# Two layers of a graph network on one core: clears in small pieces, a last lot of four groups read on two queues, and the last normalised rows on VectorE

## Chip, core and metric

The kernel runs on one core of a Trainium2 chip. The metric is the device time of one execution in microseconds (us). A core has TensorE (PE), VectorE (DVE), ScalarE (ACT), GpSimd (POOL) and SyncE (SP, which here only issues transfers), and 16 DMA engines that they share.

## What is computed

There are N = 3125 nodes with 128 features and E = 53125 directed edges (src, dst), sorted by dst, the loops included. Cut to what matters:

```python
h = relu(layernorm(x))
side = segment_sum(edge_weight[:, None] * h[dst], src, N)     # first layer: sums over src
x = x + (h + 3 * side) / 4
h = relu(layernorm(x))
m = h[src] + edge_attr                                         # second layer: softmax over dst
ex = exp(m - segment_max(m, dst, N)[dst])
agg = segment_sum(m * ex / segment_sum(ex, dst, N)[dst], dst, N)
x = x + relu(agg @ mlp_w.T + mlp_b) * scale + h
```

## The kernel before, in words

The edges are cut into G = 104 groups of 512 (`GROUP`), each held as 128 partitions by four lanes. The nodes are 25 blocks (`NBLK`) of 125; seven chunks (`CHUNKS`) hold four blocks each, the last one block.

**First phase, the messages of layer one.** The edges come sorted by dst, but their messages are summed by src. The kernel therefore sorts them through memory. For each group, in the order `ORDER`, SyncE loads a window of 64 rows of h (`hwin`), TensorE spreads them onto the 512 edges (line 1014, eight matmul instructions), ScalarE multiplies by the edge weight into one of eight slots of `msg` (line 770, four instructions), and GpSimd scatters the slot with four indirect transfers of 128 rows into `sorted_table` (line 676). ScalarE may only refill a slot once the scatter eight groups earlier has landed.

`sorted_table` is divided into lots (`LOTS`: classes of eight groups, partitions, rows for each partition, and the least number of places that are certain to be filled). A lot has partitions x rows places for each block of nodes. Before, seven lots hold 8, 16, 24, 24, 16, 8 and 8 groups. The places above the least number are filled with zeros first (`clear_lot`, line 743): ScalarE issues one transfer for a whole lot, lot 0 before the loop, lots 1 to 6 in steps 2, 8, 12, 16, 20 and 24. Their source is a part of the tile `m`. GpSimd waits for `cleared[q]` before it scatters into lot q.

When a lot's groups have all been scattered, SyncE reads it back in units of up to eight rows for each partition into a ring of six (`load_unit`, line 515; a unit waits for the sum of the unit six before it). Reads are issued in SyncE's own order, between window loads, `AHEAD` = 4 steps behind the step that uses them, while SyncE itself runs up to eight groups ahead of TensorE. VectorE compares the row numbers with the node numbers (a pick, line 1273), and TensorE multiplies picks by rows into `ps_sum` (line 963); VectorE adds a chunk's sums to `xs` (`add_side`, line 1286). `SPANS` says in which steps of the loop a lot's units are summed; TensorE and VectorE each run through a fixed program of `STEPS` steps, so that a unit that is late holds all groups behind it. In the steps up to 103 groups are handled too; later steps have units only.

**The bridge.** After the loop the last lot is read, seven units. VectorE picks units 0, 2, 4 and 6, GpSimd units 1, 3 and 5 (line 687) once its scatters are done; GpSimd also waits for the sum of the unit three before. For each chunk VectorE adds the sums and takes the statistics (lines 1188 and 1191), ScalarE the deviation (line 716), VectorE scale and shift (lines 1196 and 1198, in program order after the next chunk's statistics), and ScalarE writes `hs`, four rows of blocks at 0.48 us each (line 725). SyncE writes two parts for each chunk to `h2_table` (line 556).

**Second phase.** When `h2_table` is complete GpSimd gathers the rows of h for each group with four indirect transfers (line 697), and VectorE, TensorE and ScalarE run the softmax over segments as a pipeline over the groups, then the product with `mlp_w` and the output. The change touches nothing of this loop but what it starts from.

Of the kernel before, what the change touches and what calls it, by code (L numbers as in the profile page):

```python
# [50 lines left out]
LOTS = ((1, 114, 2, 100), (2, 112, 4, 224), (3, 120, 5, 376), (3, 120, 5, 376), (2, 112, 4, 224), (1, 114, 2, 100),  # L51
        (1, 114, 2, 100))
# [3 lines left out]
CLEARERS = 32  # L56
ZERO_CUTS = 8
# [7 lines left out]
def gnn_kernel(nc, x, src, dst, edge_attr, edge_weight, mlp_w, mlp_b, scale, out):  # L65
# [24 lines left out]
    assert PER_CLASS * CLASSES == G and PER_CLASS % BATCH == 0 and sum(a for a, _, _, _ in LOTS) == CLASSES  # L90
# [4 lines left out]
    LOT_END = [PER_CLASS * sum(a for a, _, _, _ in LOTS[:q + 1]) for q in range(len(LOTS))]  # L95
# [44 lines left out]
    def spare_places(q):  # L140

        return bass.AP(sorted_table.tensor, (LOT_AT[q] + LOT_LEAST[q]) * ROW,
                       [[CLEAR_ROWS[q] * ROW, CLEARERS], [LOT_ROOM[q] * ROW, NBLK], [1, CLEAR_ROWS[q] * ROW]])

# [7 lines left out]
    with ExitStack() as ctx:  # L152
# [104 lines left out]
        zeros = m[:, :, :, :].rearrange("p s j c -> p (s j c)")[:, 0:ZEROS]  # L257
# [28 lines left out]
        part_told = sem("part_told")  # L286
# [12 lines left out]
        src_real = sem("src_real")  # L299
        dst_real = sem("dst_real")  # L300
        rel_done = sem("rel_done")
        same_done = sem("same_done")
# [149 lines left out]

        LOADS = (3, 2 + LANES, 2 + LANES)
# [26 lines left out]
        def _(sp):  # L480
# [26 lines left out]
            def load_unit(u):  # L507
                q, c, some = UNITS[u]
                if u == FIRST_OF[q]:
                    for s in range(SLOTS):  # L510
                        sp.wait_ge(scattered[s], 16 * LANES * len(range(s, LOT_END[q], SLOTS)))
                    sp.wait_ge(cleared[q], 16)
                if u >= RING:
                    sp.wait_ge(unit_summed, u - RING + 1)
                sp.dma_start(ring[0:LOT_PARTS[q], u % RING, 0:len(some) * LOT_ROWS[q], :]
                             .rearrange("p (b r) c -> p b (r c)", b=len(some)),
                             sorted_rows(q, some)).then_inc(ring_loaded[u % RING], 16)

            for n in range(STEPS + AHEAD):
# [24 lines left out]
                if n in range(5 * SLOTS, 6 * SLOTS):  # L544
                    if n == 5 * SLOTS:
                        sp.wait_ge(pad_cleared, 16)
                        for q in range(len(LOTS)):
                            sp.wait_ge(cleared[q], 16)
# [57 lines left out]
        def _(pool):  # L606
            nc.gpsimd.iota(part_col[:, :], pattern=[[1, 1]], base=0, channel_multiplier=1,
                           allow_small_or_imprecise_dtypes=True).then_inc(part_told, 1)
# [60 lines left out]
            for n in range(G):  # L669
# [3 lines left out]
                if n == 0 or lot_of(n) != lot_of(n - 1):  # L673
                    pool.wait_ge(cleared[lot_of(n)], 16)
# [35 lines left out]
        def _(act):  # L710
            def normalize(turn, done, left):
# [8 lines left out]
                for c, ch in enumerate(CHUNKS):  # L720
                    if c + 1 < NCH:
                        deviation(c + 1)
                    act.wait_ge(shift_done, turn * NCH + c + 1)
# [16 lines left out]
            CLEAR_STEPS = (2, 8, 12, 16, 20, 24)  # L740

            def clear_lot(q):
                act.dma_start(spare_places(q), zeros[0:CLEARERS, 0:CLEAR_ROWS[q] * ROW]
                             .rearrange("p (a c) -> p a c", a=1).to_broadcast([CLEARERS, NBLK, CLEAR_ROWS[q] * ROW])) \
                  .then_inc(cleared[q], 16)

            act.wait_ge(zeroed, 1)
            clear_lot(0)
# [891 lines left out]
```

## Time and profile before

| what | value |
|---|---|
| median of 3 executions | 1172.0 us (1167.26 to 1172.07) |
| profiled execution | 1171.4 us, its span 1169.6 us |
| mean granted TensorE clock | 0.845 |
| busy: TensorE, VectorE, ScalarE, GpSimd | 948.1, 732.6, 569.0, 832.9 us |
| moved by DMA | 147.83 MB, mean 126 GB/s |

The span is the time from the first to the last instruction; the device time has some 1.8 us more around it. Busy shares are means over both phases, so what a change in one phase is worth has to be read from the stretch itself: who waits there for whom, and what the conveyor of that phase is. The granted clock is a share of TensorE's full speed. The rows are in a section of their own below.

### The profile page before, as it was taken

The numbers are of one execution on the slowest core, as the hardware profiler recorded it, in microseconds if no ns is written. First come the engines' busy times: TensorE is split into PE (matmuls) and PEld (weight loads), VectorE is DVE, ScalarE is ACT, GpSimd is POOL, SyncE is SP. The second block draws the span as 40 slices with busy tenths as digits, with TensorE's granted clock in tenths as the row PEclk, the third lists the DMA queues.
The fourth block names the chain that finished last, engine by engine and source line by source line (L and its number), as shares of the span: only waits on it lengthen the run. The fifth ranks groups of instructions, "written<-read, shape, count | busy, mean of one in ns | idle before, by whom it ended". The sixth has DMA issues, their size and how long they took to land.

```text
span 1169.6 us, 19640 instructions
## 1 busy us (share of the span) xinstructions
PE 948.1 (81%) x5407; PEld 785.7 (67%) x5407; DVE 732.6 (63%) x1150; ACT 569.0 (49%) x1764; POOL 832.9 (71%) x907
## 2 busy tenths in 40 slices
PE   3995699999999999997336878778787788787886
PEld 2764577787888888887335666666666666665665
DVE  8433355544553454676266888788777778778984
ACT  3331123322222222231045777777777777778774
POOL 6777567777777777777447777777777777777750
PEclk9999675766665567898777999999999999999988
DMA  6797855643444355674222433333333333333312
GB/s 198 173 208 200 217 122 144 185 122 99 132 124 121 103 151 168 186 211 157 100 89 80 109 105 107 104 99 105 108 105 108 103 99 105 108 106 97 96 45 57
DMA packets 91254, 147.83 MB, mean 126 GB/s; under 512 B 19240, under 2 KB 46904, under 8 KB 91186
## 3 DMA queue, kind: packets, MB, share of 16 engines
q1 hardware_dynamic: 57810, 73.84, 22.7%
q0 software_dynamic: 26848, 55.60, 16.1%
q10 hardware_dynamic: 6528, 17.60, 7.0%
q8 instruction: 29, 0.48, 0.2%
q14 instruction: 39, 0.32, 0.1%
HBM read 97.12 MB, written 49.84 MB: 126 GB/s over the span
## 4 chain that ended last, share of the span: by engine, by line
POOL 36%; PE 35%; issue 14%; DMA 7%; DVE 4%; ACT 2%; SPq 1%; ACTq 0%; DVEq 0%; POOLq 0%
POOL msg L697 33%; PE ps_sum L963 15%; PE ps_b L1014 11%; DMA ring<-sorted_table 6%; PE ps_cap L934 3%; PE ps_mt L970 3%; POOL sorted_table L676 3%; DVE bank L1295 1%; POOL bank L687 1%; PE ps_sum L960 1%; PE ps_cap L914 1%; DMA sorted_table<-msg,place_t 1%; PE ps_sum L1065 1%; DVE stats L1188 0%; DVE bank L1273 0%
## 5 line engine op out<-in xcount | busy, mean ns | idle before, releaser
L676 POOL DMA_INDIRECT sorted_table<-msg,place_t x416 | 398.5, 958 | 143.5 <-issue 122.9
L697 POOL DMA_INDIRECT msg<-h_table,rows x416 | 398.3, 957 | 138.7 <-issue 125.8
L770 ACT ACTIVATE msg<-ps_b,w_t 128x128 f32<-128x128 f32 x416 | 118.6, 368 | 373.8 <-PE ps_b L1014 369.9
L1065 PEld LDWEIGHTS ps_sum<-bank 128*128 128x128 f32 x1664 | 209.5, 198 | 59.0 <-issue 53.6
L963 PE MATMUL ps_sum<-ring,bank 120*125 120x128 f32 (+2 forms) x1200 | 214.1, 348 | 32.0 <-DVE bank L1273 18.2
L963 PEld LDWEIGHTS ps_sum<-ring,bank 120*125 120x125 f32 (+2 forms) x1200 | 201.1, 257 | 40.6 <-issue 33.1
L1065 PE MATMUL ps_sum<-bank 128*128 128x64 f32 x1664 | 203.3, 277 | 2.9 <-DVE bank L1429 2.9
L1295 DVE TENSOR_SCALAR bank<-ps_mt,part_col 64x512 f32<-64x512 f32 x104 | 77.1, 742 | 201.4 <-PE ps_mt L970 201.4
L1014 PE MATMUL ps_b<-hwin,bank 64*128 64x128 f32 x832 | 171.5, 367 | 13.2 <-DVE bank L1295 12.7
L1014 PEld LDWEIGHTS ps_b<-hwin,bank 64*128 64x128 f32 x832 | 145.8, 261 | 34.3 <-DVE bank L1295 22.2
L1422 DVE TENSOR_TENSOR_SCAN bank<-ps_cap,bank 128x511 f32<-128x511 f32 x104 | 133.2, 1281 | 3.7
L1445 DVE TENSOR_TENSOR m<-m,msg 128x512 f32<-128x512 f32 x104 | 72.5, 697 | 98.0 <-DMA msg<-h_table,rows 98.0
L1418 DVE TENSOR_TENSOR_SCAN bank<-ps_cap,bank 128x512 f32<-128x512 f32 x104 | 132.7, 1276 | 0.4
L1273 DVE TENSOR_TENSOR bank<-ps_mt,ring 120x625 f32<-120x625 f32 (+4 forms) x94 | 87.5, 943 | 58.7 <-DMA ring<-sorted_table 57.7
L1043 PE MATMUL ps_cap<-cap_g,identb 104*128 104x512 bf16 x104 | 42.1, 404 | 99.2 <-DVE bank L1422 99.0
L1053 PE MATMUL ps_b<-m,minus 128*128 128x512 f32 x208 | 117.2, 648 | 0.0
L800 ACT ACTIVATE far<-iota_w,rel_minus 128x64 f32<-128x64 f32 x416 | 110.6, 342 | 0.0
L1043 PEld LDWEIGHTS ps_cap<-cap_g,identb 104*128 (+1 forms) x104 | 10.1, 97 | 121.1 <-issue 95.9
L793 ACT COPY bank<-ps_mt 128x512 f32<-128x512 f32 x104 | 61.1, 588 | 57.8 <-PE ps_mt L1075 57.3
L1075 PE MATMUL ps_mt<-ident,m 128*128 128x128 f32 x416 | 64.4, 278 | 17.9 <-DVE m L1445 17.7
L1429 DVE TENSOR_TENSOR bank<-m,ps_b 128x512 f32<-128x512 f32 x104 | 69.5, 668 | 10.0 <-ACT ps_b L840 9.1
L1051 PEld LDWEIGHTS ps_b<-ident,bank 128*128 128x128 f32 x416 | 67.7, 205 | 4.8 <-issue 1.9
(156 smaller groups left out, 1005.3 us busy)
## 6 DMA issues: line engine op xcount, KB each, us to landing
m<-in_edge_attr_dram SPq DMA_DIRECT2D x103, 256.0 KB, 2.7
ring<-sorted_table SPq DMA_DIRECT2D x50, 309.4 KB
sorted_table<-m ACTq DMA_DIRECT2D x4, 2887.5 KB, 19.8
ring<-sorted_table SPq DMA_DIRECT2D x24, 462.0 KB
ring<-sorted_table SPq DMA_DIRECT2D x18, 470.2 KB
sorted_table<-msg,place_t POOLq DMA_INDIRECT x416
msg<-h_table,rows POOLq DMA_INDIRECT x416
sorted_table<-m ACTq DMA_DIRECT2D x3, 1650.0 KB, 12.8
```

The costliest lines, as they stand in the source:

```text
L676: nc.gpsimd.indirect_dma_start(sorted_table[:, :], bass.IndirectOffsetOnAxis(ap=place_t[:, n, j:j + 1], axis=0), msg[:, s, j, :], None).th ...
L697: nc.gpsimd.indirect_dma_start(gathered[:, g % LANDING, j, :], None, h2_table[:, :], bass.IndirectOffsetOnAxis(ap=rows[:, g, j:j + 1], axi ...
L770: copied = nc.scalar.activation(msg[:, s, j, 0:D], ps_b[:, b, j, :], ACT.Copy, scale=w_t[:, g, j:j + 1])
L800: nc.scalar.activation(far[:, j, :], iota_w[:, :], ACT.Abs, bias=rel_minus[:, bass.ds(g, 1), j:j + 1].rearrange("p a j -> p (a j)")) \
L963: mm = pe.matmul(ps_sum[0:NP_, k % 2, at:at + D], picks[0:of, t, i * wide + r, :], ring[0:of, u % RING, i * wide + r, 0:D], start=(r == 0 ...
L1014: mm = pe.matmul(ps_b[:, b, j, :], here[:, b, j, :], hwin[:, s, :], start=True, stop=True)
L1053: pe.matmul(ps_b[:, b, :, :].rearrange("p j c -> p (j c)"), minus[:, :], m[:, (k - 2) % SLOTS, :, :].rearrange("p j c -> p (j c)"), start= ...
L1065: mm = pe.matmul(ps_sum[:, b, q * WINDOW:(q + 1) * WINDOW], ec[:, b, q, j, :], oh[:, b, j, :], start=(j == 0), stop=(j == LANES - 1))
L1273: nc.vector.tensor_tensor(picks[0:of, u % PICKS, 0:wide, :], nodes[0:of, :].rearrange("p (a n) -> p a n", a=1) .to_broadcast([of, wide, NP_]),
L1295: nc.vector.tensor_scalar(here[:, n % 2, :, :], ps_mt[0:WINDOW, 0, :].rearrange("p (e j) -> p j e", j=LANES), part_col[0:WINDOW, 0:1], Non ...
L1418: nc.vector.tensor_tensor_scan(now, ps_cap[:, 0, :], mt[:, b, :], before, ALU.min, ALU.max).then_inc(scan_done, 1)
L1422: nc.vector.tensor_tensor_scan(back, ps_cap[:, 0, GROUP - 1:0:-1], back, mx[:, c, GROUP - 1:GROUP], ALU.min, ALU.max) \
```

## The change

- The last class of eight groups becomes two lots of four groups each, with 80 partitions of two rows (before: 114 of two), so there are eight lots; `LOTS` now counts in batches of four groups. `SPANS` gives lot 4 the steps 96 to 104 (before to 107), lot 5 104 to 108, lot 6 108 to 112, and the loop has one step more.
- Each lot is cleared in five pieces of five blocks. Lot 0's are issued before the loop; those of lot 1 in steps 1 to 5; those of every later lot q in steps from the end of lot q-2 on to two groups before its own first group, for example 8, 10, 13, 16 and 19 for lot 2, 24 to 41 for lot 3, and 96, 96, 96, 97 and 97 for lot 7. The zeros have a tile of their own, and SyncE's wait for all clears at n = 40 is gone.
- The last lot's reads are shared: SyncE issues units 0, 2, 4 and 6, ScalarE units 1, 3 and 5, before it normalises.
- The rows of the last two chunks (five blocks) are normalised by VectorE (`norm_rows`), a multiply-add for each block and one maximum for the chunk.
- Some semaphores are merged (`part_told` into `window_cols`, `src_real` and `dst_real` into `ends_real`, `same_done` into `rel_done`).

```diff
-LOTS = ((1, 114, 2, 100), (2, 112, 4, 224), (3, 120, 5, 376), (3, 120, 5, 376), (2, 112, 4, 224), (1, 114, 2, 100),
-        (1, 114, 2, 100))
+LOTS = ((2, 114, 2, 100), (4, 112, 4, 224), (6, 120, 5, 376), (6, 120, 5, 376), (4, 112, 4, 224), (2, 114, 2, 100),
+        (1, 80, 2, 32), (1, 80, 2, 32))
+ACT_CHUNKS = 5
...
+    PIECES = [(a, a + 5) for a in range(0, NBLK, 5)]
+    CLEAR_FROM = [0] + [max(1, LOT_END[q - 2] if q >= 2 else 1) for q in range(1, len(LOTS))]
+    CLEAR_TO = [0] + [LOT_END[q - 1] - 2 for q in range(1, len(LOTS))]
+
+    def clears_at(n):
+        return [(q, piece) for q in range(1, len(LOTS)) for i, piece in enumerate(PIECES)
+                if CLEAR_FROM[q] + i * (CLEAR_TO[q] - CLEAR_FROM[q]) // len(PIECES) == n]
...
-    SPANS = ((16, 28), (32, 52), (56, 78), (80, 96), (96, 107), (107, 111))
+    SPANS = ((16, 28), (32, 52), (56, 78), (80, 96), (96, 104), (104, 108), (108, 112))
...
-        zeros = m[:, :, :, :].rearrange("p s j c -> p (s j c)")[:, 0:ZEROS]
+        zeros = sb("zeros", [WINDOW, ZEROS])[:, :]
...
+        def read_unit(eng, u):
+            q, c, some = UNITS[u]
+            if u == FIRST_OF[q] or q == LAST and u == FIRST_OF[q] + 1:
+                for s in range(SLOTS):
+                    eng.wait_ge(scattered[s], 16 * LANES * len(range(s, LOT_END[q], SLOTS)))
+                eng.wait_ge(cleared[q], 16 * len(PIECES))
+            if u >= RING:
+                eng.wait_ge(unit_summed, u - RING + 1)
+            eng.dma_start(ring[0:LOT_PARTS[q], u % RING, 0:len(some) * LOT_ROWS[q], :]
+                         .rearrange("p (b r) c -> p b (r c)", b=len(some)),
+                         sorted_rows(q, some)).then_inc(ring_loaded[u % RING], 16)
...
-                        for q in range(len(LOTS)):
-                            sp.wait_ge(cleared[q], 16)
...
-            for u in range(FIRST_OF[LAST], len(UNITS)):
+            for u in range(FIRST_OF[LAST], len(UNITS), 2):
                 load_unit(u)
...
-                sp.wait_ge(h2_done, ch[-1] + 1)
+                if c < ACT_CHUNKS:
+                    sp.wait_ge(h2_done, ch[-1] + 1)
+                else:
+                    sp.wait_ge(h_last, NCH + c - ACT_CHUNKS + 1)
...
-                    pool.wait_ge(cleared[lot_of(n)], 16)
+                    pool.wait_ge(cleared[lot_of(n)], 16 * len(PIECES))
...
-            clear_lot(0)
+            for a0, a1 in PIECES:
+                clear_blocks(0, a0, a1)
...
-                if n in CLEAR_STEPS:
-                    clear_lot(1 + CLEAR_STEPS.index(n))
+                for q, (a0, a1) in clears_at(n):
+                    clear_blocks(q, a0, a1)
...
-            normalize(1, h2_done, 0)
+            for u in range(FIRST_OF[LAST] + 1, len(UNITS), 2):
+                read_unit(act, u)
+            normalize(1, h2_done, 0, ACT_CHUNKS)
...
+            def norm_rows(c, ch):
+
+                dve.wait_ge(shift_done, NCH + c + 1)
...
+                for a in ch:
+                    lined = nc.vector.tensor_scalar(hs[:, a, :], xs[0:NP_, a, :], rstd[:, a:a + 1], shift[:, a:a + 1],
+                                                    ALU.mult, ALU.add)
+                lined.then_inc(h_raw, 1)
+                dve.wait_ge(h_raw, NCH + c - ACT_CHUNKS + 1)
+                rows_of = hs[:, ch[0]:ch[-1] + 1, :]
+                nc.vector.tensor_scalar(rows_of, rows_of, 0.0, None, ALU.max).then_inc(h_last, 1)
...
                 if c >= 1:
                     norm_scale(1, c - 1, CHUNKS[c - 1])
+                    if c - 1 >= ACT_CHUNKS:
+                        norm_rows(c - 1, CHUNKS[c - 1])
             norm_scale(1, NCH - 1, CHUNKS[-1])
+            norm_rows(NCH - 1, CHUNKS[-1])
```

## Rows read from the trace of the kernel before

**Rows 1.** The page, chain of work that ended last, shares of the span by line.

```profile
POOL msg L697 33%; PE ps_sum L963 15%; PE ps_b L1014 11%; DMA ring<-sorted_table 6%; PE ps_cap L934 3%; PE ps_mt L970 3%; POOL sorted_table L676 3%; DVE bank L1295 1%; POOL bank L687 1%; PE ps_sum L960 1%; PE ps_cap L914 1%; DMA sorted_table<-msg,place_t 1%; PE ps_sum L1065 1%; DVE stats L1188 0%; DVE bank L1273 0%
```

**Rows 2.** Busy by stretch: PE, PEld, DVE, ACT, POOL, granted clock, DMA share, GB/s.

```profile
151.50:565.30 413.80, 390.54 (x1999) 334.49 (x1997) 212.23 (x339) 105.32 (x413) 314.09 (x328) 0.70 0.51 144
565.30:606.85 41.55, 17.35 (x102) 16.35 (x102) 21.34 (x83) 13.54 (x34) 13.90 (x25) 0.71 0.36 113
606.85:1169.60 562.75, 439.82 (x2876) 353.86 (x2876) 432.44 (x554) 410.38 (x1165) 400.59 (x419) 0.94 0.35 96
```

**Rows 3.** One line's instructions, 676: duration ns min/median/max, first and last start.

```profile
L676 POOL DMA_INDIRECT sorted_table<-msg,place_t x416: 952/958/1092, 30.3 to 564.4; - x139
```

**Rows 4.** Timeline of GpSimd: start, us, what, idle before and its releaser.

```profile
143.72 0.95 POOL L676 DMA_INDIRECT sorted_table<-msg,place_t  x1 [7.58 <-ACT msg L770]
...
151.49 0.96 POOL L676 DMA_INDIRECT sorted_table<-msg,place_t  x1 [3.02 <-ACT msg L770]
```

**Rows 5.** Chain in order of time, 70 to 152 us: start, us, what.

```profile
78.73 21.53 DMA ring<-sorted_table
...
114.97 19.40 DMA ring<-sorted_table
```

**Rows 6.** DMA issues of the page: count, KB each, median us to landing.

```profile
sorted_table<-m ACTq DMA_DIRECT2D x4, 2887.5 KB, 19.8
```

**Rows 7.** Chain in order of time, the bridge.

```profile
564.35 2.29 DMA sorted_table<-msg,place_t
...
570.52 12.55 DMA ring<-sorted_table
...
598.19 0.70 DVE xs L1286
...
602.34 1.55 ACT hs L725 x4
...
605.16 1.43 DMA h_table<-hs
```

**Rows 8.** Timeline of SyncE's queue, reads of the last lot, one of five alike.

```profile
573.90 3.33 SPq L515 DMA_DIRECT2D ring<-sorted_table  x1
```

**Rows 9.** Timeline of GpSimd, its picks of the last lot, one of three.

```profile
589.93 4.62 POOL L687 TENSOR_SCALAR bank<-iota_n,ring 114x125 f32<-114x125 f32 x8 [2.16 <-DMA ring<-sorted_table]
```

**Rows 10.** Groups by line and form, VectorE's picks: busy, mean ns, idle before.

```profile
L1273 DVE TENSOR_TENSOR bank<-ps_mt,ring 112x1000 f32<-112x1000 f32 x24 | 28.3, 1184 | 0.0
...
L1273 DVE TENSOR_TENSOR bank<-ps_mt,ring 114x1000 f32<-114x1000 f32 x15 | 17.9, 1196 | 57.7 <-DMA ring<-sorted_table 57.7
```

**Rows 11.** Timeline of ScalarE, the second deviation of the first normalisation.

```profile
8.01 0.30 ACT L716 ACTIVATE std<-meanvar,eps_col 125x4 f32<-125x4 f32 x1 [2.06 <-DVE meanvar L1191]
```

**Rows 12.** Timeline of TensorE, last units of lot 5 (16 instructions a unit).

```profile
547.59 6.89 PE L963 MATMUL ps_sum<-ring,bank 114*125 114x128 f32 x32 [5.18 <-DVE xs L1286]
555.40 4.20 PE L963 MATMUL ps_sum<-ring,bank 114*125 114x128 f32 x36 [0.91 <-DVE xs L1286]
```

**Rows 13.** Busy by stretch, reads of 112 partitions, then of 114 alone.

```profile
500.00:515.00 15.00, 15.00 (x110) 13.34 (x110) 10.83 (x17) 4.43 (x18) 11.47 (x12) 1.00 0.90 247
...
573.00:581.00 8.00, 3.75 (x16) 3.48 (x16) 2.30 (x3) 0.00 (x0) 4.65 (x8) 0.69 0.41 140
```

**Rows 14.** Timeline of VectorE, one chunk of the bridge and the pick behind it.

```profile
590.23 0.68 DVE L1286 TENSOR_TENSOR xs<-ps_sum,xs 125x512 f32<-125x512 f32 x1
...
592.53 0.40 DVE L1273 TENSOR_TENSOR bank<-ps_mt,ring 114x250 f32<-114x250 f32 x1
```

**Rows 15.** VectorE's operations with one source: timeline, then group by form.

```profile
65.85 0.22 DVE L1333 TENSOR_SCALAR minus<-ident 128x128 f32<-128x128 f32 x1
...
L1234 DVE TENSOR_SCALAR ps_cap<-ps_cap,block_col 100x512 f32<-100x512 f32 x26 | 19.3, 743 | 0.8 <-PE ps_cap L914 0.6
```

**Rows 16.** Line 770 by stretch: ACT busy, four instructions a group, granted clock, DMA.

```profile
151.50:534.00 382.50, 92.35 (x324) 0.68 0.52 145
360.00:420.00 60.00, 11.40 (x40) 0.50 0.40 110
```

More of the change, by code:

```diff
@@ L89, in gnn_kernel @@
     BN = BATCH * NBLK
-    assert PER_CLASS * CLASSES == G and PER_CLASS % BATCH == 0 and sum(a for a, _, _, _ in LOTS) == CLASSES
+    assert PER_CLASS * CLASSES == G and PER_CLASS % BATCH == 0 and sum(a for a, _, _, _ in LOTS) == NB
     LOT_PARTS = [p for _, p, _, _ in LOTS]
@@ L94, in gnn_kernel @@
     LOT_LEAST = [least for _, _, _, least in LOTS]
-    LOT_END = [PER_CLASS * sum(a for a, _, _, _ in LOTS[:q + 1]) for q in range(len(LOTS))]
+    LOT_END = [BATCH * sum(a for a, _, _, _ in LOTS[:q + 1]) for q in range(len(LOTS))]
     LOT_AT = [NBLK * sum(LOT_ROOM[:q]) for q in range(len(LOTS))]
@@ L507, in load_unit @@
             def load_unit(u):
[L508 to L511, printed above, removed]
-                    sp.wait_ge(cleared[q], 16)
[L513 to L517, printed above, removed]
+                read_unit(sp, u)
             for n in range(STEPS + AHEAD):
@@ L710, in _, with normalize @@
         def _(act):
-            def normalize(turn, done, left):
+            def normalize(turn, done, left, chunks=NCH):
                 def deviation(c):
@@ L722, in normalize @@
                         deviation(c + 1)
+                    if c >= chunks:
+                        continue
                     act.wait_ge(shift_done, turn * NCH + c + 1)
@@ L739, in _, with clear_blocks @@
                    .then_inc(lists_loaded, 16)
[L740 to L745, printed above, removed]
+            def clear_blocks(q, a0, a1):
+                act.dma_start(spare_places(q, a0, a1), zeros[0:CLEARERS, 0:CLEAR_ROWS[q] * ROW]
+                             .rearrange("p (a c) -> p a c", a=1)
+                             .to_broadcast([CLEARERS, a1 - a0, CLEAR_ROWS[q] * ROW])).then_inc(cleared[q], 16)
             act.wait_ge(zeroed, 1)
-            clear_lot(0)
+            for a0, a1 in PIECES:
+                clear_blocks(0, a0, a1)
             normalize(0, h_done, 1)
@@ L989, in _ @@
                 if n == 2:
-                    pe.wait_ge(src_real, 1)
+                    pe.wait_ge(ends_real, 2)
                     pe.wait_ge(lists_ready, 1)
@@ L1191, in norm_stats @@
                     nc.vector.bn_aggr(meanvar[:, a, :], stats[:, a, :]).then_inc(aggr_done, 1)
+            def norm_rows(c, ch):
+                dve.wait_ge(shift_done, NCH + c + 1)
+                if c == ACT_CHUNKS:
+                    dve.wait_ge(h_raw, NCH)
+                    dve.wait_ge(h_last, NCH)
+                    dve.wait_ge(short_written, 16 * NCH)
+                    dve.wait_ge(h_written, 16 * NCH)
+                for a in ch:
[5 more added lines that the diff above has]
+                nc.vector.tensor_scalar(rows_of, rows_of, 0.0, None, ALU.max).then_inc(h_last, 1)
             def norm_scale(turn, c, ch):
@@ L1214, in _ @@
             dve.wait_ge(lists_loaded, 16 * 9)
[L1215 to L1217 removed]
+            nc.vector.tensor_copy(dst_f[:, :], dst_g[:, :]).then_inc(ends_real, 1)
+            nc.vector.tensor_copy(src_f[:, :], src_g[:, :]).then_inc(ends_real, 1)
+            dve.wait_ge(ends_real, 2)
             nc.vector.tensor_scalar(block_f[:, :], src_f[:, :], float(-(NP_ // 2)), 1.0 / NP_, ALU.add, ALU.mult) \
@@ L1403, in _ @@
               .then_inc(beyond_ready, 1)
-            dve.wait_ge(h2_done, NBLK)
+            dve.wait_ge(h2_done, CHUNKS[ACT_CHUNKS][0])
+            dve.wait_ge(h_last, 2 * NCH - ACT_CHUNKS)
             nc.vector.tensor_tensor(rs[0:NP_, :, :], xs[0:NP_, :, :], hs[:, :, :], ALU.add).then_inc(r_done, 1)
```

31 lines of the change are left out of this document (12 added, 19 removed).

## The prediction

> **What bounds the kernel now.** I read the page first: its chain of work is shared by GpSimd (line 697, the gathers) and TensorE (lines 963 and 1014) [rows 1]. That is an average over two phases, so the next view was busy time by stretch [rows 2]: scatters until 565.3 us, a bridge of 41.55 us in which the last lot is read, summed and normalised, and gathers with the softmax from 606.85 us on. The change touches the first two and nothing of the third, so its 562.8 us stay.
>
> The scatters: GpSimd issues 416 (104 groups of four), 0.958 us each, the first at 30.3 us and the last at 564.4 us [rows 3]. The next starts about 0.30 us after the last ends, so one costs 1.263 us, a group 5.05 us, and 416 end 525 us after the first began. They took 535. The 10 us between are two holes: GpSimd idles 7.58 and 3.02 us for ScalarE's messages, where 0.30 is the usual gap [rows 4]; 7.28 + 2.72 = 10.0 us. So TensorE is named by the chain, but GpSimd is the conveyor: a gain in this phase is at most 10.0 us, whatever happens to TensorE.
>
> Why the messages were late: the chain of waits before the holes is two reads of lot 0 into the ring, 21.53 us from 78.73 and 19.40 us from 114.97 [rows 5]. VectorE waits for each in its program order at a pick, and TensorE, then ScalarE, behind it. In that time the large clears of lots 2, 3 and 4 are under way, each about 19.8 us from issue to landing [rows 6].
>
> **Bridge, second half of the change.** The last scatter lands at 566.6; the reads of the last lot then arrive one after the other, the last that the chain names 12.55 us after its issue [rows 7]. SyncE is held 3.33 us per issue, because its queue drains one read of 470 KB in 3.4 us [rows 8]. GpSimd makes every second unit's picks in 4.62 us, the last from 589.93 us [rows 9]. All DMA waits of the picks (57.7 us) stand at units with 114 partitions, none at those with 112 [rows 10]. The sixth chunk's sum is added at 598.19, which is 32.9 us after the scatters' end E = 565.3; the first gather starts 8.7 us behind that [rows 7].
>
> **The change, part by part.**
>
> *Clears in 40 pieces.* Lot 0's reads meet three pieces of lot 2 (n = 13, 16, 19), a fifth of a lot each, instead of whole lots on end. I take a fifth of 19.8 us, 4 us, as the most that one piece adds to a read; the tail's undisturbed pace is 3.4 us [rows 8]. A read then takes 4 to 10 us, not 20. To be hidden it may be 15 us late, since SyncE issues it three to four steps ahead. I therefore take both holes as gone: 10.0 us. Bounds: nothing gained if the reads of 114 partitions stay slow for another reason, 10.0 at most. The 33 further issues cost ScalarE about 0.32 us each, 11 us in all, in an engine that waits most of this phase; four of them fall before the first normalisation (1.4 us). There ScalarE waits 2.06 us before its second deviation [rows 11] and VectorE uses the first only after its second chunk, so nothing is lost. Without that cover, 1.4 us. Every lot's last piece is issued three steps or more before the first scatter that waits for it, and ScalarE works ahead of GpSimd by groups, so 15 us cover a piece of 4. Clears grow by one small lot (1650 KB) and spread over the whole phase.
>
> *Zeros of their own, merged semaphores.* The memset has as many columns as before, and the merged counts wait for things long done: nothing. SyncE's wait at n = 40 for all clears had to go, otherwise it would now be a deadlock; its cost before was nothing.
>
> *Lot 5 four steps earlier in the program.* Its reads wait for group 95's scatter, E - 39, as before; its sums ended at 559.6, E - 5.7 [rows 12]. I expect the same. Lot 4 loses three steps (13 units in 8 steps): 3.5 units more at the 1.9 us of the fast level, 7 us out of a lead of several groups: nothing.
>
> *A new lot of four groups before the last.* Seven reads, seven picks, 50 products and seven additions more, 20 us before E at the earliest (group 99). TensorE reaches it at E - 5. A unit of 8 rows costs 3.45 us at the slow of its two levels (1.2 GHz; two units 6.89) and 1.87 at the fast one (2.4 GHz; 2.25 units 4.20) [rows 12]. TensorE was at the fast level when lot 5 ended and now goes on without a pause, so I take 2.1 us with the additions between: 6.25 units, 13 us, end E + 8. At the slow level, 3.75: E + 18.4.
>
> *The last lot, 80 partitions of two rows instead of 114.* Same seven units, 338 KB each instead of 481. Pace of a read: in the tail 140 GB/s at a DMA share of 0.41, in the stretch that reads 112-partition units 247 GB/s at 0.90, scatters included [rows 13]. 
>
> The Trainium skill has the rule for this (DMA: Bandwidth & Descriptors, section "Why a DMA increments its semaphore by 16 and not by 1"): a copy from SyncE or ScalarE runs on the largest number of DMA engines up to 16 that divides its outer dimension, which makes 6 engines for 114 and 16 for 80 and 112. By that rule the trace's share of 0.41 agrees, and a unit would take an estimated 0.9 us. The sum below would be the same, since it is then set by the engines and not by reads.
>
> *Two queues.* ScalarE's three reads need only lot 6's early units and land by E + 6. GpSimd's first pick waits for lot 6's sixth sum, E + 6.7, the next two end at about E + 16 and E + 21: before, the last ended at E + 29.
>
> *So the bridge:* lot 6 summed E + 8, its last addition 0.4, pick of the last lot's first unit 1.2, its sum 1.9: E + 11.5. From there VectorE is the bound: 2.3 us for a chunk's addition, statistics and scale (590.23 to the pick at 592.5) [rows 14], five times, plus picks of 1.2 and 0.35: 13.05. The sixth addition starts at E + 24.6 instead of E + 32.9: 8.3, taken as 8.2. If the lot had been slow throughout: 18.4 + 0.4 + 1.2 + 3.75 + 13.05 = E + 36.8, which is 3.9 us worse than before. If reads and sums cost nothing in lot 6, the first unit is picked at E + 6 and the gain is 10.8.
>
> *VectorE normalises the last five blocks.* From the sixth addition (T): statistics and scales as before until T + 3.3; four rows at 0.22 and one maximum at most 0.74 [rows 15] give T + 5.0; then the last chunk's deviation, which ScalarE still makes after its chunk (T + 4.1, as before), scale and one row: T + 5.95. Before, ScalarE ended at about T + 5.7 and T + 6.1, and SyncE then had four issues to make; now two are made while the last block is worked on. The last landing moves from T + 8.4 to T + 7.8: 0.6 us, bounds 0 and 1.2. What VectorE does after (weights, then the 3.5 us addition for rs) ends some 5 us before the first gathered rows arrive: hidden.
>
> **Sum.** 10.0 + 8.2 + 0.6 = 18.8 us. The profiled execution took 1171.4 us (span 1169.6, 1.8 around it), close to the median 1172.0. 1171.4 - 18.8 = 1152.6 us.
>
> **Rivals.**
> A. *The added lot takes most of the bridge's gain.* TensorE is at its slow level for half or all of lot 6: a mean of 2.8 us per unit ends it at E + 12.6 and gives 3 us instead of 8.2 (1157.8); 3.75 throughout gives 1164.7. For it: lot 5's first pair ran slow after a 5 us pause [rows 12]. Against: there is no pause now.
> B. *The holes stay.* Lot 0 is still read as 114 partitions, and every fifth of a clear may still hold a read for long: 1171.4 - 8.8 = 1162.6. For: in the tail, with no clears, such a read is slow already. Against: 3.4 us there, 20 with the clears. This is the case that the clears don't do what they are said to.
> C. *Both*: holes stay and lot 6 is slow: 1169 to 1175, no difference.
> D. *Slower: TensorE becomes the conveyor.* Without its pauses between 87 and 134 us it may be held at the slow level for the rest. In the stretch 360 to 420 us, granted clock 0.50, ten groups took 60 us, 6.0 each against GpSimd's 5.05 [rows 16]. Over the 76 steps from 28 to 103 that is 72 us late; eight slots cover at most 40. So 32 us of new holes, 1171.4 - 18.8 + 32 = 1185. It decides where the mean step passes 5.05 + 58.8 / 76 = 5.8 us; before it was 382.5 us for 81 groups, 4.7, at a mean clock of 0.68 [rows 16]. A pause that goes gives time back to the lead, and a full lead makes new pauses.
>
> **Chances.** Likeliest case (holes gone, bridge 7 to 11 us shorter, 1149 to 1155) 0.60; A 0.16; B 0.11; C 0.08; D 0.05. The time is that of the first, 1152.6. The range goes from 1148 (bridge at its lower bound, 10.0 + 10.8 + 1.2 = 22 us, and a little) up to 1165, which takes in A and B. A measurement here can tell about 0.5% from no change, 5.9 us: faster is below 1166.1. That is the first case, A and B, 0.87, less 0.01 for a slow A that runs over: 0.86; same 0.09; slower 0.05.
>
> **What would show it.** Scatters: no idle over 1 us before line 676, the last one ending at about 555.3. Reads of lot 0 landing within 10 us. TensorE's sums of lot 6 ending 8 us behind the scatters' end, at about 1.9 us a unit. GpSimd's last pick at E + 21. The first gather at E + 33, against E + 41.5 before: about 588. The rest from there 562.8 us. Wrong if holes remain before line 676, if TensorE is granted less and the messages come late all along, if lot 6's reads or sums run beyond E + 12, or if gathers run slower than 1.25 us each, for which I see no reason.

## The result, and the profile after

The changed kernel takes 1167.2 us (median of 7 executions, 1160.7 to 1170.6) against 1171.9 us (1167.3 to 1173.0): ratio 0.9946 [0.9924, 0.9969]. It is faster, but by 4.7 us (0.5%) and not by 18.8, and the time lies outside the predicted range. Its profiled execution took 1161.2 us, one of the three shortest of the seven; the other four lie at 1167.2 to 1170.6. One thing that differs from execution to execution is the clock in the bridge (experiments 1 and 12).

The span fell from 1169.6 to 1159.5 us. In phases:

| | before | after | moved | predicted |
|---|---|---|---|---|
| start to first scatter | 30.3 | 32.2 | +1.9 | 0 |
| first scatter to scatters' end E | 535.1 | 525.4 | -9.7 | -10.0 |
| bridge, E to first gather | 41.5 | 40.3 | -1.2 | -8.8 |
| gathers | 523.7 | 523.4 | -0.3 | 0 |
| tail | 39.0 | 38.2 | -0.8 | 0 |

Two summaries of GpSimd's indirect transfers: number, ns (min/median/max), first and last start. They answer to [rows 3]; 32.2 to 556.6 is 524.4 us for 416 scatters.

```profile
L687 POOL DMA_INDIRECT sorted_table<-msg,place_t x416: 954/958/1237, 32.2 to 556.6; - x139
L708 POOL DMA_INDIRECT msg<-h_table,rows x416: 942/944/2990, 597.9 to 1121.3; - x139
```

GpSimd's waits (sum, times, longest). Of the 8.6 us for ScalarE's messages, 7.1 lie before the first scatter, as the row from its timeline shows: the two holes of [rows 4] are gone. So is what made them: at lot 0's picks VectorE waited 16.3 us for a read before, the longest of four such waits, and now waits 0.2 us, once. The last two lines are VectorE's timeline at the first such wait, before and after.

```profile
POOL sorted_table L687 <- ACT msg L782: 8.6, 6, 7.1
POOL bank L698 <- PE ps_sum L977: 12.6, 3, 9.2
POOL msg L708 <- DMA h_table<-hs: 13.8, 1, 13.8
...
32.19 1.09 POOL L687 DMA_INDIRECT sorted_table<-msg,place_t  x1 [7.10 <-ACT msg L782]
...
100.28 1.20 DVE L1273 TENSOR_TENSOR bank<-ps_mt,ring 114x1000 f32<-114x1000 f32 x1 [16.27 <-DMA ring<-sorted_table]
...
86.11 1.20 DVE L1303 TENSOR_TENSOR bank<-ps_mt,ring 114x1000 f32<-114x1000 f32 x1 [0.18 <-DMA ring<-sorted_table]
```

The chain of waits at the start. Lot 0's five pieces hold ScalarE from 5.04 to 10.2 us, one issue for up to 1.93 us. It can take its first deviation only at 10.24, and the second right behind it; before, the first was taken at 5.65 and the second at 8.01 [rows 11].

```profile
5.04 0.34 ACTq L754
5.41 0.46 ACTq L754
5.90 1.21 ACTq L754
7.14 1.09 ACTq L754
8.26 1.93 ACTq L754
10.24 0.31 ACT std L727
```

VectorE's picks by shape (count | busy, mean ns | idle before them). Against [rows 10]: 13.6 us of waits are left at 114 partitions, nearly all in lot 5, and the new shape with 80 waits for no read. SyncE's queue, by contrast, issues such a read in 0.31 us, where one with 114 partitions held it 4.61 us while scatters ran ([rows 8] had 3.33 without them).

```profile
L1303 DVE TENSOR_TENSOR bank<-ps_mt,ring 114x1000 f32<-114x1000 f32 x12 | 14.3, 1194 | 13.6 <-DMA ring<-sorted_table 13.6
L1303 DVE TENSOR_TENSOR bank<-ps_mt,ring 80x1000 f32<-80x1000 f32 x9 | 10.4, 1187 | 0.5 <-PE ps_sum L977 0.5
...
530.89 4.61 SPq L468 DMA_DIRECT2D ring<-sorted_table  x1
541.71 0.31 SPq L468 DMA_DIRECT2D ring<-sorted_table  x1
```

The timeline of the bridge (E = 557.6; in brackets idle time and what ended it). The trace counts two matmul instructions for each product: the three groups of 32, 32 and 36 instructions are the 50 products of lot 6, the 100 instructions are those of the last lot.

```profile
554.81 3.73 PE L977 MATMUL ps_sum<-ring,bank 80*125 80x128 f32 x32 [1.54 <-DVE bank L1303]
558.83 3.76 PE L977 MATMUL ps_sum<-ring,bank 80*125 80x128 f32 x32 [0.29 <-DVE xs L1316]
562.80 4.20 PE L977 MATMUL ps_sum<-ring,bank 80*125 80x128 f32 x36 [0.21 <-DVE xs L1316]
566.74 4.65 POOL L698 TENSOR_SCALAR bank<-iota_n,ring 80x125 f32<-80x125 f32 x8 [9.19 <-PE ps_sum L977]
568.73 21.66 PE L977 MATMUL ps_sum<-ring,bank 80*125 80x128 f32 x100 [1.74 <-DVE bank L1303]
579.47 4.62 POOL L698 TENSOR_SCALAR bank<-iota_n,ring 80x125 f32<-80x125 f32 x8 [2.21 <-PE ps_sum L977]
589.58 0.69 DVE L1316 TENSOR_TENSOR xs<-ps_sum,xs 125x512 f32<-125x512 f32 x1 [1.15 <-PE ps_sum L977]
```

And the same by stretch: length, busy time of TensorE, its weight loads, VectorE, ScalarE and GpSimd, granted clock, DMA share, GB/s.

```profile
549.00:567.10 18.10, 15.88 (x136) 15.14 (x136) 13.15 (x19) 0.00 (x0) 7.06 (x8) 1.00 0.71 185
568.70:579.00 10.30, 10.27 (x48) 10.30 (x49) 5.91 (x22) 1.32 (x4) 7.32 (x13) 0.50 0.23 53
579.00:590.40 11.40, 11.40 (x54) 11.10 (x53) 7.93 (x37) 6.60 (x18) 4.62 (x8) 0.50 0.24 68
```

Lot 6 ran at 2.4 GHz (clock 1.00) and its sums ended at 567.0, E + 9.4. Then the granted clock is 0.50, 1.2 GHz, and TensorE is busy without a gap for 21.66 us, 3.47 us a unit. It is the bound where VectorE was expected to be; VectorE is busy 7.9 of the last 11.4 us. GpSimd waits for TensorE, not for a read. The sixth addition starts at 589.58, E + 32.0; the forecast was E + 24.6, and before it was E + 32.9 [rows 7].

### The profile page after: what moved, and what is told of

It is laid out like the page before. It is cut to its first block, busy times and chain, and to the rows that moved or that the text cites. A ratio compares the mean times of both kernels' runs of the same rounds, so it can differ in the third digit from the quotient of the medians.

```text
span 1159.5 us, 19925 instructions
## 1 busy us (share of the span) xinstructions
PE 958.8 (83%) x5505; PEld 797.9 (69%) x5505; DVE 744.2 (64%) x1174; ACT 568.9 (49%) x1759; POOL 833.1 (72%) x907
## 4 chain that ended last, share of the span: by engine, by line
POOL 40%; PE 28%; issue 16%; DVE 6%; DMA 4%; ACT 3%; ACTq 1%; DVEq 0%; SPq 0%; POOLq 0%
POOL msg L708 29%; POOL sorted_table L687 12%; PE ps_sum L977 10%; PE ps_b L1028 8%; DMA ring<-sorted_table 3%; PE ps_cap L948 3%; PE ps_mt L984 2%; DVE bank L1325 1%; PE ps_sum L1079 1%; ACT far L814 1%; DVE bank L1303 1%; PE ps_sum L974 1%; DMA sorted_table<-msg,place_t 1%; PE ps_b L1067 1%; ACT bank L851 1%
## 5 line engine op out<-in xcount | busy, mean ns | idle before, releaser
L977 PE MATMUL ps_sum<-ring,bank 120*125 120x128 f32 (+3 forms) x1300 | 231.2, 349 | 30.6 <-DVE bank L1303 20.1
L977 PEld LDWEIGHTS ps_sum<-ring,bank 120*125 120x125 f32 (+3 forms) x1300 | 218.0, 258 | 39.5 <-issue 27.5
L1028 PE MATMUL ps_b<-hwin,bank 64*128 64x128 f32 x832 | 168.4, 362 | 13.4 <-DVE bank L1325 12.5
L1028 PEld LDWEIGHTS ps_b<-hwin,bank 64*128 64x128 f32 x832 | 143.0, 256 | 34.1 <-DVE bank L1325 20.9
L1303 DVE TENSOR_TENSOR bank<-ps_mt,ring 120x625 f32<-120x625 f32 (+6 forms) x101 | 94.9, 952 | 34.2 <-DMA ring<-sorted_table 32.4
L1067 PE MATMUL ps_b<-m,minus 128*128 128x512 f32 x208 | 114.4, 633 | 0.0
L1057 PEld LDWEIGHTS ps_cap<-cap_g,identb 104*128 (+1 forms) x104 | 10.2, 98 | 123.6 <-issue 101.4
```

Of the source, the lines that this page charges most:

```text
L977: mm = pe.matmul(ps_sum[0:NP_, k % 2, at:at + D], picks[0:of, t, i * wide + r, :], ring[0:of, u % RING, i * wide + r, 0:D], start=(r == 0 ...
L1028: mm = pe.matmul(ps_b[:, b, j, :], here[:, b, j, :], hwin[:, s, :], start=True, stop=True)
L1067: pe.matmul(ps_b[:, b, :, :].rearrange("p j c -> p (j c)"), minus[:, :], m[:, (k - 2) % SLOTS, :, :].rearrange("p j c -> p (j c)"), start= ...
L1303: nc.vector.tensor_tensor(picks[0:of, u % PICKS, 0:wide, :], nodes[0:of, :].rearrange("p (a n) -> p a n", a=1) .to_broadcast([of, wide, NP_]),
```

## The experiments

Each is timed against the kernel before on the same chip. The phase of the gathers, whose code is the same in all of them, takes 523 to 532 us from profile to profile, so times of different chips compare by ratio, and phases by themselves. "Bridge" is E to first gather. The diffs are cut to the lines that matter.

**1. The changed kernel once more** (a comment differs), as the base for the others.

> The changed kernel unaltered, once more. Its seven executions so far lie between 1160.7 and 1170.6 us, three of them within 1 us of 1161 and four from 1167 up. Theory T (clock): what varies is the clock that TensorE is granted; in a long execution TensorE falls behind the scatters in lot 3 or 4 and GpSimd gets new holes of 5 to 10 us in all, while the bridge is about 40 us in every one. Rival R (bridge): scatters always end at about 557 us and the bridge varies between 40 and 47 us. Either way the median is 1161 to 1168 and the times are spread by more than 5 us.

Measured 1171.7 us (1163.5 to 1181.6, 11 executions), ratio 0.9947 [0.9916, 0.9977]. First scatter 31.9, scatters 525.4 us, bridge 39.3. The spread was expected, the median was expected lower. In the profiled execution there are none of theory T's new holes. Again lot 6 at 2.4 GHz, and then the last lot at 1.2:

```profile
561.50 4.19 PE L977 MATMUL ps_sum<-ring,bank 80*125 80x128 f32 x36 [0.21 <-DVE xs L1316]
567.44 21.67 PE L977 MATMUL ps_sum<-ring,bank 80*125 80x128 f32 x100 [1.74 <-DVE bank L1303]
...
550.00:560.00 10.00, 8.17 (x73) 7.81 (x72) 8.47 (x11) 0.00 (x0) 5.74 (x6) 1.00 0.65 169
570.00:580.00 10.00, 10.00 (x49) 10.00 (x49) 7.11 (x31) 2.21 (x6) 6.54 (x13) 0.50 0.09 23
```

**2. The clears alone**: the kernel before, with each lot cleared in five pieces at the new steps from zeros of their own; lots, queues and normalisation as before.

```diff
-                if n in CLEAR_STEPS:
-                    clear_lot(1 + CLEAR_STEPS.index(n))
+                for q, (a0, a1) in clears_at(n):
+                    clear_blocks(q, a0, a1)
```

> The kernel before with the clears alone changed: 35 pieces, zeros of their own, seven lots and the bridge as before. Theory (what the two traces show): the holes of 10.0 us go, the start is 1.9 us later because ScalarE's queue is held by the first five pieces, the bridge stays 41.5: about 1163.5, scatters ending near 557.5. Rival: the holes went in the changed kernel because the lots and steps changed; then this one still has holes and takes 1170 or more.

Measured 1166.7 us (1165.3 to 1169.5), 0.992 [0.9899, 0.9941]. Scatters 525.3 us, first scatter at 32.8, bridge 40.6. The clears bring all that the whole change brings, and their 6 executions lie within 4 us of each other where the 11 of the changed kernel spread by 18. The rest of the change is worth nothing or costs.

**3. Whole clears in the changed kernel**, at the old steps, the eighth lot's at 28.

```diff
-    PIECES = [(a, a + 5) for a in range(0, NBLK, 5)]
+    PIECES = [(0, NBLK)]
+    CLEAR_STEPS = (2, 8, 12, 16, 20, 24, 28)
```

> The changed kernel with whole-lot clears at the old steps (2, 8, 12, 16, 20, 24, and 28 for the eighth lot). Theory: the holes near 140 us come back (5 to 10 us), the start is at 30.3 again, and the bridge is 40 to 41 us: 1167 to 1171. Rival (the spread clears collide with the reads of lots 2 to 4, so that early clears are better there): TensorE keeps a larger lead in lots 3 and 4 and the time is equal to or below the changed kernel's.

Measured 1180.4 us (1172.4 to 1186.3), 1.0035 [1.0009, 1.0061]: slower than the kernel before. The holes are back (20.3 us of waits for messages, scatters 535.5), and the bridge is 48.0 us at clock 0.50, where 40 to 41 was expected: so a slow bridge does not need the pieces. The waits of GpSimd:

```profile
POOL sorted_table L687 <- ACT msg L782: 20.3, 12, 7.6
```

**4. Lot 0 cleared in one transfer**, all other lots in pieces.

```diff
-            for a0, a1 in PIECES:
-                clear_blocks(0, a0, a1)
+            clear_blocks(0, 0, NBLK)
```

> The changed kernel with lot 0 cleared in one transfer, all other lots in pieces. Theory: ScalarE's queue is held 0.34 us instead of 5.2 us before the first deviation, the first scatter is at 30.3 us instead of 32.2, and everything behind it moves by 1.9 us: 1.9 us faster than the changed kernel. Rival: the first scatter is late for another reason (the zeros' own tile); then it stays at 32.2.

Measured 1171.2 us, 0.9954 [0.9927, 0.998]; one execution of 2790 us stays unexplained. The first scatter is at 30.4 instead of 31.9. So the five issues cost 1.5 us at the start in these two profiles (experiment 11 has another start); in the time of the whole kernel this can't be told from experiment 1.

**5. The lots alone**: SyncE issues all reads of the last lot and ScalarE normalises all blocks.

```diff
-ACT_CHUNKS = 5
+ACT_CHUNKS = 7
...
-            for u in range(FIRST_OF[LAST] + 1, len(UNITS), 2):
-                read_unit(act, u)
```

> The changed kernel with two parts undone: all seven last reads on SyncE's queue, and ScalarE normalises all rows. Clears in pieces and the eighth lot stay. Theory T (the eighth lot costs TensorE 50 products that it makes at 3.47 us a unit when it is granted half clock): this one is like the changed kernel, 0 to 2 us above it, with the same spread of 10 us and more between executions, and 4 to 6 us above the kernel with the clears alone. Rival (ScalarE's reads or VectorE's rows are what costs): it equals the kernel with the clears alone, 0.992 of the kernel before.

Measured 1168.3 us (1166.5 to 1174.7), 0.9899 [0.9881, 0.9917], better than the changed kernel's 0.9947 and 0.9951 on other chips. That is not what theory T said (0 to 2 us above the changed kernel), but what the rival said (0.992, as with the clears alone). So two queues and VectorE's rows together may cost some 0.5% beside the eighth lot; what the record has on each of them stands further down, and it does not add up to that much. The profile, of the longest execution (1174.7), has clock 0.50 through the whole bridge, 48.5 us, as long as any with VectorE's rows and two queues: the slow bridge comes without them. With 6 executions here, it is open whether the better median is a smaller share of slow bridges by chance or by the edit.

From the sixth addition to the first gather it takes 8.68 us, the changed kernel 8.31; but the first gather itself takes 1.86 us here and 2.99 there. The lines are the timeline of VectorE's addition for `rs` and of the first gather, in experiment 5 and then in the changed kernel:

```profile
603.30 3.49 DVE L1436 TENSOR_TENSOR rs<-xs,hs 125x3200 f32<-125x3200 f32 x1 [0.47 <-ACT hs L738]
605.88 1.86 POOL L708 DMA_INDIRECT msg<-h_table,rows  x1 [14.16 <-DMA h_table<-hs]
...
596.43 3.49 DVE L1439 TENSOR_TENSOR rs<-xs,hs 125x3200 f32<-125x3200 f32 x1
597.89 2.99 POOL L708 DMA_INDIRECT msg<-h_table,rows  x1 [13.79 <-DMA h_table<-hs]
```

**6. One last lot of eight groups, 114 partitions**, with the `SPANS` of the kernel before; all else as changed (two queues, VectorE's rows).

```diff
-        (1, 80, 2, 32), (1, 80, 2, 32))
+        (2, 114, 2, 100))
```

> The changed kernel with the last eight groups as one lot of 114 partitions of two rows, and the old steps for lots 4 and 5. Clears in pieces, two queues and VectorE's rows stay. Theory T: no sums of an extra lot stand before the last one, the spread between executions falls to about 4 us, as with the clears alone. The two queues do not speed a read of 114 partitions if it runs on 6 DMA engines whichever queue issues it: reads still land 3.4 us apart, the bridge is 39 to 41 us, about 0.991. If two queues double the pace of such reads, the bridge is 34 to 36 us and the ratio 0.987.

Measured 1171.0 us (1169.5 to 1173.2), 0.9921 [0.9907, 0.9935]. Bridge 40.9 us, against 40.6 with one queue (experiment 2). GpSimd still waits for each of its reads:

```profile
570.30 4.67 POOL L698 TENSOR_SCALAR bank<-iota_n,ring 114x125 f32<-114x125 f32 x8 [11.36 <-DMA ring<-sorted_table]
576.94 4.64 POOL L698 TENSOR_SCALAR bank<-iota_n,ring 114x125 f32<-114x125 f32 x8 [1.97 <-DMA ring<-sorted_table]
583.47 4.64 POOL L698 TENSOR_SCALAR bank<-iota_n,ring 114x125 f32<-114x125 f32 x8 [1.88 <-DMA ring<-sorted_table]
```

**7. The same with 112 partitions.**

```diff
-        (2, 114, 2, 100))
+        (2, 112, 2, 96))
```

> As the kernel with one last lot, but that lot has 112 partitions (least number 96, the same clears of four rows). By the explanation that 112 divides by 16 and 114 does not, its reads land 1.8 us apart or less; then GpSimd's picks (3 x 4.65 us from 6 us behind the scatters) and TensorE's sums (6 x 3.5 us at half clock) are the bound: the sixth addition 25 to 29 us behind the scatters instead of 33, the bridge 33 to 37 us, ratio 0.984 to 0.988. If the partition count is nothing, it equals the lot of 114.

Measured 1163.2 us (1160.5 to 1166.0), 0.9845 [0.983, 0.9859]; bridge 34.2. Two partitions fewer take 6.8 us off the bridge of experiment 6, more than the eighth lot of 80 partitions did. Two picks of GpSimd now follow without a wait, and 64 matmul instructions (32 products) run in 9.92 us:

```profile
566.08 9.34 POOL L698 TENSOR_SCALAR bank<-iota_n,ring 112x125 f32<-112x125 f32 x16 [7.03 <-DMA ring<-sorted_table]
570.89 9.92 PE L977 MATMUL ps_sum<-ring,bank 112*125 112x128 f32 x64 [0.28 <-POOL bank L698]
```

**8. The kernel before with 112 for 114 partitions** in lots 0, 5 and 6; clears whole, one queue.

```diff
-(1, 114, 2, 100)
+(1, 112, 2, 96)
```

> The kernel before with 112 partitions (least number 96) in place of 114 in lots 0, 5 and 6, nothing else: whole clears, one queue. If reads of 114 are slow because they use few DMA engines, lot 0's reads beside the large clears take well under 20 us, the holes of 10 us shrink or go without any change to the clears, and the bridge falls by 4 to 8 us: 1154 to 1165 on a chip where the kernel before takes 1172, 0.985 to 0.994. If the clears' size alone made the holes, they stay and only the bridge moves: 0.993 to 0.997.

Measured 1163.1 us (1159.3 to 1168.6), 0.9846 [0.9826, 0.9867]. Bridge 34.5 us, with one queue as short as with two (34.2). Scatters 530.6: the holes shrink from 10.0 to about 4 us, but lot 0's reads beside the large clears still take 19.48 and 14.99 us (chain of waits; timeline):

```profile
79.47 19.48 DMA ring<-sorted_table
...
113.78 14.99 DMA ring<-sorted_table
...
138.48 0.96 POOL L676 DMA_INDIRECT sorted_table<-msg,place_t  x1 [1.77 <-ACT msg L770]
146.25 0.96 POOL L676 DMA_INDIRECT sorted_table<-msg,place_t  x1 [3.01 <-ACT msg L770]
```

**9. Last two lots as 128 partitions of one row**: half the products, 25 for each lot and 50 before.

```diff
-        (1, 80, 2, 32), (1, 80, 2, 32))
+        (1, 128, 1, 32), (1, 128, 1, 32))
```

> The changed kernel with the last two lots of four groups laid out as 128 partitions of one row instead of 80 of two; all else unaltered. It halves the products, picks and GpSimd's compares of both lots. Theory T (the eighth lot costs through TensorE's sums, 3.47 us a unit at half clock): units cost 1.75 us at most, lot 6 is summed before the scatters end plus 4 us even at half clock, the bridge is 27 to 33 us, the spread between executions falls to 5 us, ratio 0.980 to 0.985. Rival (the wait for four more groups' reads, not the sums, holds the last lot): the bridge stays near 40 us.

Measured 1156.3 us (1152.0 to 1160.2), 0.9799 [0.9778, 0.982], with experiment 11 the fastest of all; bridge 27.7. Lot 6's last products end at 560.6, 3.2 us behind E (557.4), and GpSimd's first picks wait for a read again, not for TensorE. In the last lot VectorE's six chunk additions stand at 8.0 to 19.4 us behind E, 2.3 us apart on average, which is the pace that the prediction gave VectorE. The edit halves the picks, the compares and the size of a read along with the products, so it does not tell which of them matters; but the granted clock is 0.73 on average over this bridge, and TensorE waits between units.

```profile
558.21 2.41 PE L977 MATMUL ps_sum<-ring,bank 128*125 128x128 f32 x18 [0.57 <-DVE xs L1316]
562.95 4.82 POOL L698 TENSOR_SCALAR bank<-iota_n,ring 128x125 f32<-128x125 f32 x8 [5.55 <-DMA ring<-sorted_table]
585.12 2.94 POOL L708 DMA_INDIRECT msg<-h_table,rows  x1 [14.63 <-DMA h_table<-hs]
```

**10. The changed kernel with 112 partitions in lots 0 and 5.**

```diff
-(2, 114, 2, 100)
+(2, 112, 2, 96)
```

> The changed kernel with 112 partitions (least number 96) in place of 114 in lots 0 and 5; the last two lots as they are, 80 of two rows. Lot 5's reads then land 2 us apart instead of 4, and lot 5 and lot 6 are read, picked and summed up to 8 us earlier. If reads of lot 5 set when lot 6 is summed: bridge 33 to 36 us where lot 6 is summed at full clock, 43 at half. If only TensorE's rate counts, the gain is 0 to 2 us. Ratio 0.985 to 0.992.

Measured 1169.1 us (1165.4 to 1173.1), 0.9904 [0.9881, 0.9927]; scatters 525.2, bridge 38.9. Lot 6 is read early enough to start 13 us before E, and both lots then run at clock 0.50:

```profile
543.82 21.18 PE L977 MATMUL ps_sum<-ring,bank 80*125 80x128 f32 x100 [1.78 <-DVE bank L1303]
566.57 21.67 PE L977 MATMUL ps_sum<-ring,bank 80*125 80x128 f32 x100 [1.58 <-DVE bank L1303]
```

Lot 6 ends at E + 8.2 (E = 556.8), as if it had been late and fast, and the last lot takes its 21.7 us: hence neither of the bridges expected for early reads (33 to 36 us at full clock, 43 at half). Against experiment 12 on the same chip (0.9951) it may be a little faster; the intervals touch.

**11. All together**: the diffs of experiments 4, 9 and 10 in one kernel.

> The changed kernel with three edits: lot 0 cleared in one transfer, 112 partitions in lots 0 and 5, the last two lots as 128 partitions of one row. By the theory the parts add: start 1.9 us earlier, lots 5 and 6 out of the way before the scatters end, bridge 25 to 31 us, ratio 0.977 to 0.983, the fastest of all kernels run.

Measured 1157.4 us (1156.8 to 1163.1), 0.9816 [0.9793, 0.9839], the same as experiment 9. The parts don't add up, and the trace shows where. The bridge is the same, 27.8: lot 6 is now done 5.5 us before E, but the last lot's first products start 5.9 us behind E, against 5.8 in experiment 9, since in both they wait for the last lot's first read. And the first scatter came at 32.2, not at 30.4: ahead of the second statistics one VectorE instruction, 0.16 us long in experiment 4, lasts 2.33 us, as long as GpSimd's copy beside it (timeline of the two engines):

```profile
6.83 2.35 POOL L654 COPY batches<-identb 104x2600 bf16<-104x2600 bf16 x1
6.86 2.33 DVE L1193 TENSOR_TENSOR block_col<-part_col,block_col 128x1 f32<-128x1 f32 x1
```

In experiment 4 that instruction started at 6.54, before the copy; and in the kernel before, another of VectorE's, started at 8.07 within the copy, lasts 1.12 us and ends at 9.19 with it. So the start seems to hang on a few tenths of a microsecond in the order of two engines, and the 1.5 us of experiment 4 is not sure to come. No run moved the copy to test it.

**12. The changed kernel a third time**, on the chip of experiments 9 to 11.

> The changed kernel unaltered, as the measure for the three others on the same chip. Theory T: executions in two groups, one with a bridge of 39 to 40 us and one of about 48; the median is 0.990 to 0.996 of the kernel before.

Measured 1173.9 us (1166.6 to 1178.4, 12 executions), 0.9951 [0.9926, 0.9976]. This profile, of the same program as experiment 1, fell on an execution (1171.6 us) with clock 0.50 from lot 6 on. Bridge 47.5 us, 8.2 more than in experiment 1 on another chip, whose profiled execution took 1166.3 us; scatters and gathers are 2.8 us longer, the start is 0.5 and the tail 5.1 us shorter (35.0 against 40.1), so that 5.3 us are left in the span (1169.8 against 1164.5). This is experiment 1's rival R: the scatters end as always and the bridge varies. TensorE and GpSimd in its bridge:

```profile
554.35 20.42 PE L977 MATMUL ps_sum<-ring,bank 80*125 80x128 f32 x100 [1.54 <-DVE bank L1303]
574.11 4.67 POOL L698 TENSOR_SCALAR bank<-iota_n,ring 80x125 f32<-80x125 f32 x8 [16.05 <-PE ps_sum L977]
576.35 21.66 PE L977 MATMUL ps_sum<-ring,bank 80*125 80x128 f32 x100 [1.58 <-DVE bank L1303]
...
560.00:570.00 10.00, 10.00 (x49) 10.00 (x48) 4.60 (x6) 0.00 (x0) 0.00 (x0) 0.50 0.37 101
```

## Why the prediction was wrong

**Clears in pieces: right.** 9.7 us of the 10.0 came, in every kernel with pieces (scatters 525.2 to 526.7 us) and in none without (530.6 to 535.5). The reason held in the main: experiment 8 leaves the clears whole and mends the partitions, and reads still take 15 to 19 us beside them. But its holes shrink from 10.0 to about 4 us, so the 114 partitions had a part in them too. Rival B is out, and with it C. The first reads of lots 2 and 3, of 120 partitions, are now late instead (18.8 us of VectorE's waits at those picks, at 280 and 401 us; none for a read before), but the scatters never wait for it.

**"So nothing is lost" at the start: wrong, by 1.9 us.** I took an issue as 0.32 us and set four against a pause of 2.06 us. The five in a row took 5.15 us together, up to 1.93 us for one, and all five stand ahead of the first deviation, not only in the pause before the second. The first scatter came 1.9 us later (1.5 by experiments 1 and 4), more than the 1.4 that I gave as the price without cover.

**Reads of 80 partitions, SyncE no longer held: right**, as far as the trace shows it (issue 0.31 us, no wait at a pick). 112 partitions show the pace directly: in experiment 8 VectorE starts the first two of its picks, two units apart, at 566.47 and 569.49, both on a read, 1.5 us a unit of two rows against 3.4 [rows 8]. The rule on how many engines a copy gets (the Trainium skill, DMA: Bandwidth & Descriptors, section "Why a DMA increments its semaphore by 16 and not by 1") agrees with this pace, and with the 6.8 us of bridge between 114 and 112 in experiments 6 and 7, with everything else equal.

**Lot 6 at E + 8: right in some executions** (E + 9.4 in the profile and about E + 8.4 in experiment 1), **not in all**: in experiment 12 it is at E + 16.7, where rival A had E + 18.4.

**"From there VectorE is the bound": this is the step that failed.** The 13.05 us took TensorE at 2.4 GHz for the last lot, 1.9 us a unit. In the profiles of the changed kernel its last lot ran at 1.2 GHz throughout, 3.47 us a unit, whatever lot 6 had. From lot 6's end to the sixth addition that makes 22.6 us (567.0 to 589.6), where I had 16.6 (8 to 24.6); with lot 6's 1.4 us of delay that is the 7.4 us between E + 24.6 and E + 32.0. I had written the slow level as a rival for lot 6 and let the last lot go free in both cases, though it has as many products. The slow variant of A came to E + 36.8; experiment 12 has E + 39.1. [Rows 13] had a sign of it: 16 instructions, a unit of the last lot, in 3.75 us. Where the products were halved (experiment 9), the additions did follow at the 2.3 us that I gave VectorE, against 3.4 here. So the change put fifty products more behind the scatters' last groups, to make reads short that 112 partitions already make short, and TensorE became the bound of the bridge. Where lot 6 is at 2.4 GHz too this gives 1 to 2 us of bridge, where it isn't it costs 6. Both occur in executions of this one program, on two chips. That is the likeliest reason why the median gained only 4.7 us while the profiled execution gained 10.2, but it isn't shown for each: only three executions of it were profiled, and none of those at 1176 to 1181 us, which 8 us of bridge alone don't explain.

**Two queues: nothing to be seen.** The sum had no term of its own for them, only earlier reads. Experiments 6 and 2, 7 and 8 differ by 0.4 and 0.3 us of bridge, though also in VectorE's rows, and the last two in the clears. The Trainium skill says as much (DMA: Bandwidth & Descriptors, section "Issuing engines are not separate DMA queues"): transfers of different engines run on the same 16 DMA engines, and only issue time is saved.

**VectorE's rows: 0.35 us instead of 0.6, and less than nothing in the end.** The first gather starts 8.3 us behind the sixth addition instead of 8.7, but takes 2.94 to 3.04 us in every kernel with VectorE's rows and 1.86 to 1.89 in every one with ScalarE's (before, experiments 2, 5 and 8). In all 14 profiles it ends 0.94 to 0.96 us after VectorE's addition for `rs` ends, and a usual gather takes 0.94. The prediction called that addition hidden; by these rows the gather waits for it, and VectorE's own rows push it back: it starts 6.85 us behind the sixth chunk's addition instead of 6.10. To the end of the first gather it is then 11.3 us with VectorE's rows and 10.5 with ScalarE's, so this part costs 0.75 us. The order was read from the profiles; no run moved the addition by itself.

**Rival D: out.** Behind the first scatter no hole is left: GpSimd's waits for messages sum to 1.5 us in five pieces.

**Summed:** start +1.9, scatters -9.7, bridge -1.2, gathers and tail -1.1: -10.1 in the span. Predicted -18.8; 7.6 of the difference is the bridge. What stays open is why the granted clock falls at the last lot, and why it falls before lot 6 in some executions of the same program. TensorE had been 88% busy between 549 and 567 us and had paused 1.74 us before the fall, so a long pause was not what came before it. The other way round, the clock was up again where TensorE waited between the units of the last lot: 0.98 from 578.1 to 588.7 us in experiment 2, with TensorE busy 6.6 of the 10.6 us. Open too is why experiment 5 is 0.5% better than the changed kernel.

## What to carry to other kernels

Before a lot is made smaller to shorten what follows the end of a phase, count the matmuls that this adds after that end at the lower clock as well as at the full one, and for every lot there, not only the new one; two lots of 128 partitions of one row, with half the products, picks and compares, took 13.8 us off the bridge of before (41.5 to 27.7), where two lots of 80 partitions with 50 products each took off 1.2. Large transfers beside latency-critical reads are worth cutting up and spreading, but not where several would be issued in a row in front of work. When parts of a change are independent, time each alone: here one part carried all the gain. When work moves to an engine, look at what that engine did next, and who runs beside it.

## What the runs showed that I had not expected

- Five transfers issued back to back by ScalarE took 0.34, 0.46, 1.21, 1.09 and 1.93 us each.
- Two partitions fewer (112 for 114) in three lots made the kernel before 1.5% faster (experiment 8), with only the number of places that follows from it.
- The granted clock in the same stretch of the same program was 1.00 in one profile and 0.50 in another (experiments 1 and 12, two chips), worth 8 us of bridge.
- 100 matmul instructions of 80 x 128 took 21.66 us at clock 0.50, and 36 took 4.20 us at 1.00: 0.217 and 0.117 us each.
- GpSimd's first gather ended 0.94 to 0.96 us behind the end of VectorE's large addition in all 14 profiles, whenever that was; a usual gather takes 0.94 us.
